# Multiplying in the PSUM bank: B times U first and delta after it, normed and projected rows left in their banks

**Profiler page.** How to read it: one execution, slowest core, us unless ns; L and a number is a source line. 1 busy time by engine, 2 the same in 40 slices (tenths; PEclk the granted TensorE clock), 3 DMA queues, 4 the chain that set the end, 5 groups by cost and what they waited for, 6 DMA issues and landing times.

```text
span 2408.6 us, 39351 instructions
## 1 busy us (share of the span) xinstructions
PE 1952.2 (81%) x12456; PEld 1169.6 (49%) x12456; DVE 1762.8 (73%) x4446; ACT 1609.7 (67%) x3141; POOL 1594.4 (66%) x1169
## 2 busy tenths in 40 slices
PE   2776788888898989888898989898988888766553
PEld 1333445554545555555545455555555554544333
DVE  2369797978788797979788878979797978664100
ACT  2455586877778686778777776878686877654320
POOL 0000166878777786878787777778687878777772
PEclk8899999999999999999999999999999999966565
DMA  3240526465656566474746565665748474545343
GB/s 119 77 121 22 137 56 140 94 154 115 143 113 151 118 140 141 102 181 94 180 99 140 112 153 109 152 131 125 156 92 191 92 159 90 100 86 102 68 78 73
DMA packets 353530, 283.49 MB, mean 118 GB/s; under 512 B 48064, under 2 KB 323248, under 8 KB 351024
## 3 DMA queue, kind: packets, MB, share of 16 engines
q1 hardware_dynamic: 251952, 200.69, 29.1%
q0 software_dynamic: 101376, 80.29, 24.0%
HBM read 121.46 MB, written 119.28 MB: 100 GB/s over the span
## 4 chain that ended last, share of the span: by engine, by line
PE 37%; ACT 27%; DVE 19%; issue 8%; POOL 5%; DMA 3%; SPq 2%; POOLq 0%; DVEq 0%; ACTq 0%
PE psum L1578 11%; PE psum L1603 5%; DVE hots L1452 4%; PE psum L1814 3%; ACT L1075 3%; ACT hots L1179 3%; PE psum L1815 3%; POOL acc_dram L1043 3%; ACT XT L1228 3%; PE psum L1796 2%; ACT L1221 2%; ACT PH L1221 2%; PE psum L1612 2%; PE psum L1710 2%; ACT PH L1215 2%
## 5 line engine op out<-in xcount | busy, mean ns | idle before, releaser
L1043 POOL DMA_INDIRECT acc_dram<-Y,IDA x512 | 839.4, 1639 | 192.4 <-issue 159.9
L1023 POOL DMA_INDIRECT G<-rows_dram,IDX x512 | 572.0, 1117 | 498.0 <-issue 412.6
L1452 DVE TENSOR_SCALAR_CACHE_REDUCE hots<-A,cand 96x384 f32<-96x384 f32 x720 | 400.8, 604 | 21.1 <-ACT A L1168 16.2
L1578 PE MATMUL psum<-SQ,m_all 128*128 128x384 f32 x576 | 216.5, 499 | 38.9 <-ACT SQ L1085 30.2
L1578 PE MATMUL psum<-U,m_all 128*128 128x384 f32 x576 | 219.9, 511 | 13.2 <-DVE U L1377 7.0
L1565 DVE TENSOR_TENSOR Y<-psum,GT 128x256 f32<-128x256 f32 x256 | 108.0, 422 | 154.4 <-PE psum L1805 135.0
L1796 PE MATMUL psum<-PH,w1s 128*128 128x288 f32 x512 | 193.1, 461 | 28.1 <-ACT PH L1215 12.8
L1190 ACT ACTIVATE PH<-psum 128x256 f32<-128x256 f32 x256 | 97.2, 380 | 131.8 <-PE psum L1790 130.5
L1085 ACT ACTIVATE SQ<-psum 128x768 f32<-128x768 f32 x144 | 115.4, 801 | 91.9 <-PE psum L1578 86.2
L1603 PE MATMUL psum<-stack,wconv 96*32 96x384 f32 x1536 | 157.2, 538 | 17.4 <-DMA stack<-XS 17.4
L1805 PE MATMUL psum<-w2s,PH 128*128 128x128 f32 x1024 | 169.3, 291 | 0.0
(11 more groups left out here) (205 smaller groups left out, 4780.1 us busy)
## 6 DMA issues: line engine op xcount, KB each, us to landing
stack<-XS SPq DMA_DIRECT2D x384, 100.0 KB
rows_dram<-XT SPq DMA_DIRECT2D x16, 1296.0 KB
X<-in_x SPq DMA_DIRECT2D x16, 1152.0 KB, 8.1
acc_dram<-zero_dram SPq DMA_DIRECT2D x16, 1152.0 KB
acc_dram<-XT SPq DMA_DIRECT2D x16, 1152.0 KB
FT<-acc_dram SPq DMA_DIRECT2D x96, 192.0 KB, 3.3
FB<-acc_dram SPq DMA_DIRECT2D x96, 192.0 KB, 4.0
out<-OT SPq DMA_DIRECT2D x96, 192.0 KB
```

The source lines that it names most:

```text
L1023: nc.gpsimd.indirect_dma_start(G[e % NG][:, c, :], None, rows_dram[of], bass.IndirectOffsetOnAxis(IDX[of][:, col:col + 1], 0)).then_inc(ga ...
L1043: nc.gpsimd.indirect_dma_start(acc_dram[to], bass.IndirectOffsetOnAxis(IDA[of][:, col:col + 1], 0), Y[e % NY][:, c, :], None, compute_op=A ...
L1452: last = v.tensor_scalar((GT1, EQ1, P1)[i], A[:], cand[:, i + 1:i + 2].bitcast(F32), 0.0, ALU.is_ge, ALU.add, accum_out=cnt[:, i:i + 1])
L1578: last = mm(psum[:, 2 * ps + a, 0:CH], weights, src[:, at + a * CH:at + (a + 1) * CH], start=True, stop=True)
```

**Timings so far.**

| what | before |
|---|---|
| median of three runs | 2410.05 us |
| the profiled execution, its own time | 2410.48 us |
| its span | 2408.6 us |
| TensorE busy | 1952.2 us, 81% |
| VectorE busy | 1762.8 us, 73% |
| ScalarE busy | 1609.7 us, 67% |
| GpSimd busy | 1594.4 us, 66% |
| share of the chain that ended last: PE, ACT, DVE, POOL | 37%, 27%, 19%, 5% |
| L1324 `du`, DU<-DH,U, x48 | 45.5 us, 948 ns each |
| L1329 `dbu`, DU<-DU,psum, x48 | 45.5 us, 949 ns each |
| L1356 `yn`, CL<-psum,RS, x48 | 48.7 us, 1014 ns each |
| L1362 `g`, CL<-CL,ZS, x48 | 48.6 us, 1013 ns each |
| L1391 `pr`, CL<-psum,RS, x48 | 46.0 us, 958 ns each |
| L1395 `x2`, X<-CL,X, x48 | 48.8 us, 1016 ns each |
| L1023 gather, x512 | 572.0 us, 1117 ns each |
| L1043 scatter-add, x512 | 839.4 us, 1639 ns each |

**Computes.**

```python
xc = silu(conv(xin) + cb); u = to_seq(xc, k)
x_dbl = einsum('bdl,rd->brl', u, Wx)
dt, Bm, Cm = split(x_dbl, [dtr, dtr + N], axis=1)
delta = softplus(einsum('brl,dr->bdl', dt, Wdt) + dtb)
dA = exp(delta[..., None] * A)
dBu = (delta * u)[..., None] * transpose(Bm)
h = associative_scan(comb, (dA, dBu), axis=2)
y = einsum('bdln,bnl->bdl', h, Cm) + Dp * u
y = layernorm(from_seq(y), nw, nb) * silu(z)      # g
...
xm = layernorm(xm, norm_w, norm_b) @ proj_w + proj_b
x = x + xm                                        # x2
t = tokens(x); t = t + ffn(layernorm(t))          # 16 experts, top_k of each, scatter-add
```

**Modification.** The product for the scan is formed in another order: the spread of B, in its bank, is multiplied by U in place (`du`, which now waits for `bc_pe`), and the bank is then multiplied by delta into DU (`dbu`). `yn` and `pr` write their slot in place, and `g` and `x2` read it there. TensorE's waits for the slots of `yn` become waits for `g`. In the list of operations `du` of the first third moves to just ahead of its `dbu`, and `g` of the second and last thirds to just behind their `yn`.

```diff
@@ step: the order @@
-    m.du(s, 0)
     total(5)
     decide(5)
...
     gather(7)
+    m.du(s, 0)
     m.dbu(s, 0)
     m.decay(s, 0)
...
     m.yn(s, 1)
+    m.g(s, 1)
     rest(2)
...
     turn(10)
-    m.g(s, 1)
     q.places(s)
...
     m.yn(s, 2)
+    m.g(s, 2)
     f.var1(nxt, 0)
     f.rstd1(nxt, 0)
     q.digits(s, kp)
     f.cen1(nxt, other, 1)
     f.sq1(nxt, 1)
-    m.g(s, 2)
@@ VectorE @@
             def du(self, s, t):
+                dve.wait_ge(S["bc_pe"], done(s, t))
+                v.tensor_tensor(slot(psum, t), slot(psum, t), halves(U[:, third(t)]), ALU.mult).then_inc(S["du"], 1)
+
+            def dbu(self, s, t):
                 dve.wait_ge(S["delta"], done(s, t))
-                v.tensor_tensor(DU[:, third(t)], DH[:, third(t)], U[:, third(t)], ALU.mult).then_inc(S["du"], 1)
-
-            def dbu(self, s, t):
-                dve.wait_ge(S["bc_pe"], done(s, t))
                 dve.wait_ge(S["du"], done(s, t))
-                v.tensor_tensor(halves(DU[:, third(t)]), halves(DU[:, third(t)]), slot(psum, t),
-                                ALU.mult).then_inc(S["dbu"], 1)
+                v.tensor_tensor(halves(DU[:, third(t)]), slot(psum, t), halves(DH[:, third(t)]), ALU.mult).then_inc(S["dbu"], 1)
...
             def yn(self, s, t):
                 dve.wait_ge(S["rstd2"], done(s, t))
-                v.scalar_tensor_tensor(halves(CL[:, third(t)]), slot(psum, NORM2[t]), V["onorm_w"], halves(RS[t % 2][:]),
+                v.scalar_tensor_tensor(slot(psum, NORM2[t]), slot(psum, NORM2[t]), V["onorm_w"], halves(RS[t % 2][:]),
                                        ALU.mult, ALU.mult).then_inc(S["yn"], 1)
 
             def g(self, s, t):
...
-                v.scalar_tensor_tensor(CL[:, third(t)], CL[:, third(t)], V["onorm_b"], ZS[:, third(t)],
+                v.scalar_tensor_tensor(halves(CL[:, third(t)]), slot(psum, NORM2[t]), V["onorm_b"], halves(ZS[:, third(t)]),
                                        ALU.add, ALU.mult).then_inc(S["g"], 1)
...
             def pr(self, s, t):
...
-                v.tensor_tensor(halves(CL[:, third(t)]), slot(psum, TAIL[t]), halves(RS[t % 2][:]), ALU.mult).then_inc(S["pr"], 1)
+                v.tensor_tensor(slot(psum, TAIL[t]), slot(psum, TAIL[t]), halves(RS[t % 2][:]), ALU.mult).then_inc(S["pr"], 1)
 
             def x2(self, s, par, t):
                 dve.wait_ge(S["pr"], done(s, t))
-                v.scalar_tensor_tensor(X[par][:, third(t)], CL[:, third(t)], proj_c, X[par][:, third(t)],
+                v.scalar_tensor_tensor(halves(X[par][:, third(t)]), slot(psum, TAIL[t]), proj_c, halves(X[par][:, third(t)]),
                                        ALU.add, ALU.add).then_inc(S["x2"], 1)
@@ TensorE @@
             def yc(self, s, t):
...
                 if t == 2:
-                    pe.wait_ge(S["yn"], done(s, 0))
+                    pe.wait_ge(S["g"], done(s, 0))
...
             def cen1(self, b, par, t):
                 if t == 0:
...
-                    wait(pe, S["yn"], b * TH - 1)
+                    wait(pe, S["g"], b * TH - 1)
...
             def var1(self, b, t):
                 pe.wait_ge(S["sq1"], done(b, t))
                 if t == 0:
-                    wait(pe, S["yn"], b * TH)
+                    wait(pe, S["g"], b * TH)
```

More of the change, by code:

```diff
@@ L1681, in mix_out @@
                 elif t == 1:
-                    wait(pe, *((S["yn"], done(s)) if last_image else (S["ln1"], done(s + 1))))
+                    wait(pe, *((S["g"], done(s)) if last_image else (S["ln1"], done(s + 1))))
                 else:
-                    wait(pe, *((S["yn"], done(s)) if last_image else (S["xn"], both(s + 1))))
+                    wait(pe, *((S["g"], done(s)) if last_image else (S["xn"], both(s + 1))))
                 seq = CL[:].rearrange("p (h w) -> p h w", w=WW)
```

**Predicted.** The prediction took the order of waits among VectorE, TensorE and ScalarE, more than busy time, to bound the kernel. It summed 2410 + 39 (scan wait) + 6 (norm) - 8 (GpSimd and slack) = 2447 us, range 2418 to 2466.

**Outcome.** Change in run time: +3.1%.

| | before | after |
|---|---|---|
| median, lowest and highest of the four runs of each on one chip | 2410.11 us (2408.77 to 2410.7) | 2487.32 us (2485.83 to 2489.38) |
| ratio, 95% interval | | 1.0313 (1.0301 to 1.0326) |
| span of the profiled execution | 2408.6 us | 2485.7 us |
| mean granted clock of TensorE, of full | 0.922 | 0.907 |
| GpSimd busy | 1594.4 us | 1515.4 us |

What follows compares the result with a forecast made beforehand.

Steps and rivals of the forecast that it cites:

- The direction: The whole kernel: slower with chance 0.84, within 0.2% with 0.05, faster with 0.11.
- The start of the multiply: Second third's multiply by U: waits for the spread of B, so it starts 2.8 us later than at 1100.01.
- 14 images times 2.8: Second third's multiply by U, ahead of the scan: 2.8 us later in each of 14 images, 39 us.
- The late place of the first third's multiply: Ahead of the search's decision: 0.95 us of work, 0.38 us of it idle before, delays the decision some 0.57 us.
- The norm's term: Next image's first-third variance also waits for the gate product, about 1 us, part hidden: 0.4 us times 14, or 6 us.
- The 8 us given back: GpSimd's rows beside VectorE's work may shorten, though off the chain: 8 us taken back for that and slack elsewhere.
- The rival of 2385 us: GpSimd's shorter gathers and scatters save 3 us an image and set the pace, stall absorbed later; faster had chance 0.11.
- That VectorE's operations would not change in length: VectorE's multiplies: 0.95 us from SBUF, 949 ns from a bank, so no difference in length expected.

**Why the prediction was wrong in size and right in direction.**

Predicted were 2447 us, as 39 us for a multiply that waits in front of the scan, 6 us for the next image's norm and 8 us back. Measured were 2487.32 us.

- **The direction and the main cause were right.** The main cause of the measured outcome is that VectorE's multiply of the second third by U, which needed only delta, now needs TensorE's spread of B, and stands in VectorE's order ahead of the scan. The multiply's idle time went from nothing to 40.8 us. Moving this one multiply behind the scan in the changed kernel, with nothing else changed, brought 2487 down to 2437.5 us, and adding this one wait to the kernel before, with nothing else changed, brought 2407 up to 2446 us.
- **The start of the multiply was 2.8 us late as predicted, as long as the clock held.** In seven of the twelve images with numbers 3 to 14 it was 2.71 to 3.00 us. In the other five TensorE ran at 1.2 GHz just then, the four matmuls took 2.25 to 2.59 us in place of 1.46, and it was 4.36 to 4.66 us. The mean was 3.54 us.
- **The step that failed is the sum, "14 images times 2.8": it took TensorE's clock as fixed.** The prediction never asked what thinner work would do to the engine that is waited for. By the second scan the loss was 4.35 us an image, since in eight of the twelve images another stretch at half clock follows while TensorE waits for the last delta. The changed scan product alone, with norm and projection as before, cost 69 us and not 39. The mean granted clock fell from 0.922 to 0.907, and TensorE's matmuls took 36 us more for the same instructions.
- **The late place of the first third's multiply was sized rightly where it stands and wrongly for the kernel.** Predicted were 0.57 us; alone in the kernel before it cost 0.59 us at the first scan, and 25 us in all, where 14 times 0.6 is 8. The rest goes with TensorE's clock: at the spread of B it fell in all twelve images, and at the output projection, 67 us later and not edited, in all twelve instead of six, which cost 2.9 us in one image.
- **The norm's term was too small: 6 us predicted, 16 measured.** With the scan product put back and only the normed and projected rows kept in their banks the kernel took 2426.17 us. The predicted delay of about 1 us was there: TensorE's idle time ahead of the variance went from 0.47 to 1.55 us. The prediction took more than half of it as hidden, and it left out the clock here too: in seven of twelve images the four matmuls behind this wait took 1.94 to 2.86 us in place of 1.54. It cost 1.67 us an image.
- **The 8 us given back did not come.** No sum stood behind this term. GpSimd's gathers did get shorter, from 1117 to 1008 ns in the mean, and GpSimd was busy 79 us less, but it was already off the chain (5% of it before, 2% after), so this only became idle time. Half of the saving was not the bank's: with the order and the waits of the change and the operands of before GpSimd was busy 39 us less, and with the wait alone and all operands in SBUF the gathers took 1011 ns and the kernel 39 us more. The rival of 2385 us rested on the same saving, and its sum does not come out: 3 us in each of 14 images are 42, which gives 2368 us.
- **That VectorE's operations would not change in length held nearly.** The three that write the bank in place took 960, 966 and 1022 ns, 8 to 12 ns more, and the others that read it -1 to 5 ns more. With the order and the waits of the change and the operands of the kernel before, the kernel took 2486.35 us, ratio 1.0317 against 1.0313: the place of the operands is worth nothing that can be measured.

The misses add up. The scan product cost 30 us more than its term, the norm's part 10 more, and the 8 us did not come back, 49 together; the two parts cost 9 us less together (77) than one by one (69 and 16), which leaves the 40 us between 2447 and 2487. By single steps, each alone in the kernel before: the wait 39 us, the late first multiply 25, the norm's part 16.

Where the clock fell shows which step brings which stretch at half clock. This table counts, from the clock's records in the traces, the images out of twelve in which TensorE was at half clock in each place:

| kernel | at the spread of B, second third | ahead of the second scan | at the next image's first norm | at the output projection |
|---|---|---|---|---|
| before | 0 | 0 | 0 | 6 |
| the whole change | 5 | 8 | 8 | 0 |
| before, with the one wait more | 0 | 8 | 0 | 3 |
| before, with the first multiply late | 12 | 0 | 0 | 12 |
| the scan product alone (wait and late multiply) | 10 | 12 | 0 | 2 |
| the change, with the second multiply behind the scan | 5 | 0 | 2 | 0 |
| the change, with the operands of before | 4 | 9 | 9 | 0 |
| the norm's part alone | 0 | 0 | 7 | 6 |

The stretch at the spread of B is there only with the first multiply late, the one ahead of the second scan only with the wait, the one at the norm only with the norm's part. Those at the output projection follow no single step: six before, twelve with the late multiply alone, none in the whole change.

The page "TensorE: Matmul & The Clock Gate" of the Trainium skill, section "What's actually happening", says that the array's clock has two levels, 1.2 and 2.4 GHz, and that recent activity of the engine decides between them. The trace agrees as far as it goes: the granted clock of the 2 us stretches is 0.50 or 1.00 or a mix, and it fell behind stretches in which TensorE was busy 2.19 and 1.82 of 4 us. That the wait brings the second of these falls is shown by adding and by removing it (eight images and none). The first, at the spread, starts as VectorE's wait begins and stays when the wait is taken out, so it belongs to the late first multiply. Why some images were spared is open, and the mean clock is no measure of one stall: it was 0.922 with the wait alone, which cost 39 us, and 0.905 with the late multiply alone, which cost 25.

**What to carry to other kernels.**

Reordering a product so that its first factor comes from another engine moves a wait, even when no instruction is added or gets longer: look for what stands behind that operation on its in-order engine, and put the operation just ahead of its user and behind everything that doesn't need it. When such a stall lands on a chain that passes through TensorE, the price of the wait may be a lower bound, as it was here (14 times 2.8 is 39 us, and the scan product alone cost 69): look at TensorE's busy share in the stretch, and reckon with matmuls at half clock where it gets thin, there and later in the image. The first third's multiply, moved and alone, was 0.6 us late an image and cost 25 us in that way. Time saved on an engine that holds 5% of the chain is no counterweight to a microsecond on the chain.

**What the runs showed of the hardware that was not expected.**

- A move of 0.95 us of VectorE's work put TensorE at half clock for 6 us, 67 us later, in a place where it had been thinly used but at full clock (0.96 of 2 us before, 0.47 after). The kernel before fell in this place too, but only in every second image, and with 1.22 of 2 us ahead of it in an image that fell and in one that did not. So TensorE's busy share just ahead does not decide alone; what else does was not isolated.
- A gather of GpSimd is not always 0.98 us long (its median). In the kernel before, 45 of the recorded gather rows took over 1.4 us, together 66 us too much, and 40 scans and 14 multiplies of delta by U lay beside them; after the change there were 10 such rows and 9 us. The kernel with one wait more had short gathers too (mean 1011 ns), so it is in large part a matter of which operations meet. The page "SBUF — State Buffer" of the Trainium skill, section "SBUF: two separate sides", says that VectorE and GpSimd share a pair of ports that one instruction holds to its end, a VectorE operation with two SBUF inputs among them, though that one only against a GpSimd operation that reads SBUF. The gather of 3.12 us beside such a multiply and a scan, in the kernel before, is in line with it. With the order and the waits the same, the operands in SBUF gave gathers of 1036 ns and scatter-adds of 1661, and the bank 1008 and 1617; no run shows that the ports are the reason.
- VectorE writes a PSUM bank in place nearly at the speed at which it writes SBUF: 8 to 12 ns more on 948 to 1014.
